# Two of the three operand transposes moved from TensorE and VectorE to transposing DMA

**Profile.** How to read it: one execution, slowest core, us unless ns; L and a number is a source line. 1 busy time by engine, 2 the same in 40 slices (tenths; PEclk the granted TensorE clock), 3 DMA queues, 4 the chain that set the end, 5 groups by cost and what they waited for, 6 DMA issues and landing times.

```text
span 2470.5 us, 38140 instructions; the slowest of 8 cores (2466.6 to 2470.5 us)
## 1 busy us (share of the span) xinstructions
PE 1827.7 (74%) x13436; PEld 932.7 (38%) x13436; DVE 638.0 (26%) x1646; ACT 1048.0 (42%) x1701; POOL 419.7 (17%) x297
## 2 busy tenths in 40 slices
PE   0157787978778697877868787777878777787875
PEld 0124443434334343434434443443434433343432
DVE  1111314031331403132231313223131322313132
ACT  2214445353444445344444444444443444444343
POOL 0011102031220303121030312103021210302112
PEclk9987887979888797988879797887979888797987
DMA  6520100101010000101000010101001010100000
GB/s 196 146 71 1 52 9 22 40 27 44 18 52 10 27 35 27 43 18 52 10 31 30 27 43 18 52 10 61 9 19 44 18 52 10 60 9 18 9 18 35
DMA packets 29376, 90.81 MB, mean 37 GB/s; under 512 B 7682, under 2 KB 7682, under 8 KB 29188
## 3 DMA queue, kind: packets, MB, share of 16 engines
q1 hardware_dynamic: 19972, 54.81, 6.8%
q0 software_dynamic: 9216, 33.56, 3.4%
HBM read 54.81 MB, written 33.55 MB: 36 GB/s over the span
## 4 chain that ended last, share of the span: by engine, by line
PE 62%; ACT 15%; DVE 11%; issue 5%; DMA 4%; ACTq 1%; DVEq 1%; SPq 1%; POOL 0%; POOLq 0%
PE p L656 19%; PE p L486 13%; PE p L393 12%; PE p L677 9%; ACT ep L740 8%; DVE y L452 4%; ACT aofm L542 3%; PE ps L424 3%; PE u L820 3%; ACT outb L579 2%; PE u L776 2%; DVE y L512 2%; DVE xfm L643 2%; PE p L473 1%; ACT cols L557 1%
## 5 line engine op out<-in xcount | busy, mean ns | idle before, releaser
L542 ACT ACTIVATE aofm<-y 128x1024 bf16<-128x1024 f32 x128 | 135.3, 1057 | 545.9 <-DVE y L452 395.8
L757 DVE TENSOR_TENSOR ep<-ep,m 128x2048 bf16<-128x2048 bf16 x64 | 88.0, 1374 | 1075.3 <-ACT ep L740 921.9
L524 POOL DMA_DIRECT2D out<-outb x64 | 36.7, 573 | 1782.2 <-DVE x2fm L413 1735.6
L719 PE MATMUL ps<-qfm,kfm 64*128 64x128 bf16 x1792 | 172.2, 253 | 221.1 <-ACT ep L740 217.5
L486 PE MATMUL p<-wt,x2fm 128*128 128x512 bf16 x1024 | 334.0, 500 | 0.0
L740 ACT ACTIVATE ep<-ps 128x512 bf16<-128x512 f32 x496 | 296.1, 597 | 83.0 <-PE ps L719 8.4
L656 PE MATMUL p<-xfm,wq 128*128 128x512 bf16 x1024 | 249.3, 409 | 91.2 <-DVE xfm L643 91.2
L393 PE MATMUL p<-wo,aofm 128*128 128x512 bf16 x1024 | 308.7, 469 | 0.0
L656 PE MATMUL p<-xfm,wk 128*128 128x512 bf16 x1024 | 223.6, 379 | 0.0
L677 PE MATMUL p<-wv,xfm 128*128 128x512 bf16 x1024 | 223.6, 379 | 0.0
L719 PEld LDWEIGHTS ps<-qfm,kfm 64*128 64x128 bf16 x1792 | 106.9, 107 | 269.8 <-issue 265.0
(11 more groups left out here) (84 smaller groups left out, 1743.5 us busy)
## 6 DMA issues: line engine op xcount, KB each, us to landing
x_sb<-x SPq DMA_DIRECT2D x16, 2048.0 KB, 8.7
out<-outb POOLq DMA_DIRECT2D x64, 512.0 KB, 2.9
y<-Wq SPq DMA_DIRECT2D x8, 512.0 KB, 3.9
y<-Wk SPq DMA_DIRECT2D x8, 512.0 KB, 3.9
y<-Wv SPq DMA_DIRECT2D x8, 512.0 KB, 4.3
y<-Wo SPq DMA_DIRECT2D x8, 512.0 KB, 4.5
y<-Wf SPq DMA_DIRECT2D x8, 512.0 KB, 4.7
y<-Vr SPq DMA_DIRECT2D x8, 16.0 KB, 2.1
```

What stands on the lines that cost most here:

```text
L542: tok = kb.emit("ac", lambda e: e.activation(aofm[:].rearrange("p c f -> p (c f)"), ybuf[:], AF.Square, accum_out=cols[:, C_VAR:C_VAR + 1] ...
L719: e.matmul(b[:, r:r + 128], ks, qs, start=True, stop=True))
L757: tok = kb.emit("ve", lambda e, epc=ep_cur: e.tensor_tensor(out=epc, in0=epc, in1=m01[:].unsqueeze(1).broadcast_to([128, 16, 128]), op=ALU ...
```

**Timings so far.**

| | before |
|---|---|
| time, median of 2 runs | 2475.64 us (2474.44 to 2476.84) |
| profiled execution: time, span of its slowest core | 2472.47 us, 2470.5 us |
| spans of the 8 cores | 2466.6 to 2470.5 us |
| TensorE matmul busy | 1827.7 us (74%), 13436 instructions |
| ScalarE busy | 1048.0 us (42%) |
| VectorE busy | 638.0 us (26%) |
| GpSimd busy | 419.7 us (17%) |
| granted TensorE clock, mean by core | 0.85 |
| chain that ended last | PE 62%, ACT 15%, DVE 11%, issue 5%, DMA 4% |
| in it, the copies into `xfm` (L643) | 2% |
| transposes of `xb` on TensorE (L634) | x512, 32.8 us |
| transposes of `x2b` on TensorE (L407) | x512, 39.5 us |
| wait of TensorE for `xfm` before the q matmuls (L656) | 91.2 us |

**Reference program.**

```python
q, k, v = x @ Wq + bq, x @ Wk + bk, x @ Wv + bv        # x: (16, 4096, 1024), 16 heads of 64
# windows of 128 tokens; each looks at itself (causal) and at the window before
dots = einsum('bwie,bwje->bwij', q, k_own_and_previous) * 64 ** -0.5
attn = softmax(where(masked, mask_value, dots))
x = layernorm(x + (attn @ v) @ Wo + bo)
x = layernorm(x + x @ W.T + b + (x @ V_r) @ C.T)
```

**Modification.** The TensorE transposes of `xb` and `x2b` and the VectorE copies behind them are taken out. In their place the SP queue issues one transposing DMA for each 128x128 block, 8 per window for either tensor, from SBUF to SBUF. Those of `xb` follow the casts (third turn of a group). Those of `x2b` are issued after the first norm, in the turn that computes it, so one turn earlier than the TensorE transposes stood. All are in one queue, in program order. The transposes of `ao` stay as they were.

```diff
--- before.py
+++ after.py
@@ -34,7 +34,7 @@
         self.ops = {e: [] for e in ENGS}
         self.cnt = {"pe": 0, "ac": 0, "ve": 0, "gp": 0,
                     "di0": 0, "di1": 0, "dx0": 0, "dx1": 0, "dc": 0,
-                    "do0": 0, "do1": 0}
+                    "do0": 0, "do1": 0, "dt0": 0, "dt1": 0}
         self.hwm = {}
 
     def emit(self, eng, fn, waits=(), inc=None, n=1):
@@ -186,7 +186,8 @@
     sem_ve = ctx.enter_context(nc.semaphore("sem_ve"))
     sem_gp = ctx.enter_context(nc.semaphore("sem_gp"))
     dma_sems = {k: ctx.enter_context(nc.semaphore(f"sem_{k}"))
-                for k in ("di0", "di1", "dx0", "dx1", "dc", "do0", "do1")}
+                for k in ("di0", "di1", "dx0", "dx1", "dc", "do0", "do1",
+                          "dt0", "dt1")}
     sems = {"pe": sem_pe, "ac": sem_ac, "ve": sem_ve, "gp": sem_gp, **dma_sems}
     block = ctx.enter_context(nc.Block())
 
@@ -401,21 +402,17 @@
 
         def post_X(gi):
             pw = gi % 2
-            u0bf = u0[:].bitcast(BF16)
             x2b_r = R[f"x2b_{pw}"]
             x2fm_r = R[f"x2fm_{pw}"]
-            fns = [(lambda e, c=c, pw=pw: e.transpose(
-                u0bf[0:128, c * 128:(c + 1) * 128],
-                x2b[:, pw, c * 128:(c + 1) * 128], ident[:])) for c in range(NCH)]
-            tok = kb.group("pe", fns, waits=x2b_r.rd() + R["u0"].wr(), inc="pe")
+            xw = x2b_r.rd() + x2fm_r.wr()
+            for c in range(NCH):
+                tok = kb.emit("sy", lambda e, c=c, pw=pw: e.dma_start_transpose(
+                    x2fm[:, pw, c, :],
+                    x2b[:, pw, c * 128:(c + 1) * 128]),
+                    waits=xw, inc="dt1", n=16)
+                xw = []
             x2b_r.did_rd(tok)
-            R["u0"].did_wr(tok)
-            tok = kb.emit("ve", lambda e, pw=pw: e.tensor_copy(
-                out=x2fm[:, pw], in_=u0bf[0:128, 0:1024].rearrange(
-                    "p (c f) -> p c f", c=NCH)),
-                waits=R["u0"].rd() + x2fm_r.wr(), inc="ve")
-            R["u0"].did_rd(tok)
-            x2fm_r.did_wr(tok)
+            x2fm_r.did_wr(("dt1", kb.cnt["dt1"]))
 
         def post_XR(gi):
             pw = gi % 2
@@ -598,6 +595,15 @@
                               waits=R[f"x{parc}"].rd() + xres.wr(), inc="gp")
                 R[f"x{parc}"].did_rd(tok)
                 xres.did_wr(tok)
+                xw = R["xfm"].wr() if w2 == 0 else []
+                for c in range(NCH):
+                    tok = kb.emit("sy", lambda e, w2=w2, c=c: e.dma_start_transpose(
+                        xfm[:, c, w2 * W:(w2 + 1) * W],
+                        xb[:, w2, c * 128:(c + 1) * 128]),
+                        waits=xres.rd() + xw, inc="dt0", n=16)
+                    xw = []
+                xres.did_rd(tok)
+            R["xfm"].did_wr(("dt0", kb.cnt["dt0"]))
 
         for gi in (range(NW + 2) if PHASE >= 1 else []):
             att = gi < NW
@@ -609,7 +615,6 @@
                 post_A1(gi - 1)
                 pre_B(gi - 1)
             if gi - 2 >= 0 and PHASE >= 4:
-                post_X(gi - 2)
                 pre_C2(gi - 2)
 
             if att and wt_ == 0:
@@ -627,27 +632,6 @@
                     R["vprev"].did_wr(tok)
                     R["v"].did_rd(tok)
 
-                for w2 in range(STW):
-                    xres = R[f"xb{w2}"]
-                    bank, bres = ps[w2], R[f"s{w2}"]
-                    bbf = bank[:].bitcast(BF16)
-                    fns = [(lambda e, c=c, bb=bbf, s=w2: e.transpose(
-                        bb[0:128, c * 128:(c + 1) * 128],
-                        xb[:, s, c * 128:(c + 1) * 128], ident[:]))
-                        for c in range(NCH)]
-                    tok = kb.group("pe", fns,
-                                   waits=xres.rd() + bres.wr() + R["ident"].rd(),
-                                   inc="pe")
-                    xres.did_rd(tok)
-                    bres.did_wr(tok)
-                    tok = kb.emit("ve", lambda e, w2=w2, bb=bbf: e.tensor_copy(
-                        out=xfm[:, :, w2 * W:(w2 + 1) * W],
-                        in_=bb[0:128, 0:1024].rearrange("p (c f) -> p c f", c=NCH)),
-                        waits=bres.rd() + (R["xfm"].wr() if w2 == 0 else []),
-                        inc="ve")
-                    bres.did_rd(tok)
-                    if w2 == STW - 1:
-                        R["xfm"].did_wr(tok)
                 for dst, wmat, bias, dres in [(qfm, wq, bqc, R["qfm"]),
                                               (kfm, wk, bkc, R["kfm"])]:
                     for co in range(NCH):
@@ -790,6 +774,7 @@
             if gi - 1 >= 0 and gi - 1 < NW and PHASE >= 4:
                 post_B1(gi - 1)
                 post_B2(gi - 1)
+                post_X(gi - 1)
             if gi - 2 >= 0 and PHASE >= 4:
                 post_CORR(gi - 2)
 
```

**Predicted.** The prediction took TensorE and the order of work behind it to bound the kernel. Its terms were 2476 - 110 (group starts) + 30 (first group) + 380 (stalls), about 2775 us, range 2385 to 3250 us.

**After the run.** The edit cost 17.5% of the run time.

The changed kernel takes 2909.41 us (median of 11 runs) against 2474.27 us for the kernel before (10 runs): ratio 1.1752, 95% interval 1.174 to 1.1765, so 435 us or 17.5% slower. Medians in this document are over all executions; ratios leave out those in which one die ran at a lower clock than the other. The profiled execution spans 2903.5 us, against 2470.5 us before.

The account below looks back on a forecast made before the run.

Parts of the forecast that it names:

- The removed work gains only at a group's start, about 7 us each: At group starts TensorE's q matmuls begin about 7 us earlier, 110 us over 16 groups; in ordinary turns next to nothing.
- The 32 and 8 DMAs have 20.7 us from the first cast to the use of `x2b`, and TensorE stalls once in each of 15 groups: In a group's third turn SP gets 40 transposing DMAs in 20.7 us, 0.52 us each; TensorE stalls about 25 us.
- Each DMA takes 1.1 us, so the stall is 25 us and 380 us in all: On the SP queue: 40 DMAs take 44 us plus some 2 us landing; 15 stalls of about 25 us, 380 us.
- at 0.8 us a DMA: Cheaper case on the SP queue: stalls of 13 us each and a kernel time near 2580 us.
- Other turns have 11.4 us of slack for their 8 DMAs and do not stall: Outside the burst, 11.4 us lie between x2b's end and its use; this slack is gone only at 1.6 us a DMA.
- First group, 30 us: At the kernel's start nothing hides the first group's 32 transposes of xb, adding 30 us.
- The strongest way to the other side: SP transposes leave every 0.47 us, the burst fits 20.7 us, all group gains stay: 2385 us; faster by over 2%: 0.29.

**Why the prediction was right, and where its sizes were off.**

**Main cause.** The kernel became 17.5% slower (2474.27 to 2909.41 us) because each transposing DMA of a 128x128 block holds the SP queue for 1.2 to 1.3 us, and in every group of four windows but the last 8 urgent ones (`x2b`, the result of the first norm) stand behind 32 others (`xb`, the input of the next group) in that queue. They take 41.69 us to issue in the group read. TensorE waits 26.9 to 33.0 us for the transposed `x2b` in each of 15 groups, 458.4 us together, and 501.1 us over the run with the small waits. With the same 1024 DMAs in another order, the 32 spread in eights between the others, the wait was 67.4 us and the kernel took 2461.55 us (span 2456.4 us, against 2470.5 before the change and 2903.5 after it). With one DMA for eight blocks it took 2348.04 us (span 2348.2). With `x2b` alone or `xb` alone moved to DMA the span grew by 83 and by 39 us, and by 433 us with both. Traffic is not the cause: in the spread version the queue moved the same 88.50 MB. Nor is the clock by itself: the mean granted clock is 0.79 in the changed kernel, 0.84 in the spread one and 0.85 before, and it is 0.50 in the stall read.

**The removed work gains only at a group's start, about 7 us each: right.** The forecast took there 1.95 us of transposes and 5.96 us of waiting for their copies. In the version with one DMA for eight blocks, where hardly a DMA wait is left, a group is 7.9 us shorter than before. (The forecast let this stretch begin where TensorE leaves the `ao` transposes; in the row those of `x2b` stand between, 0.44 us that the change drops too.) In ordinary turns the dropped 0.45 us of transposes turned into waiting: 4.13 us before ScalarE's exponentials let TensorE on became 4.58. One detail was wrong: ScalarE was not in time for the first q banks, and TensorE waits 1.8 to 2.0 us for it. It costs next to nothing: the first 16 q matmuls now take 3.6 us, the full-clock time, and the granted clock of the q matmuls is 1.00 where it was 0.89 behind the idle stretch. All 64 took 15.62 us then, and now take 15.9 to 16.1 with the wait.

**The 32 and 8 DMAs have 20.7 us from the first cast to the use of `x2b`, and TensorE stalls once in each of 15 groups: right, in place and number.** The stall is at the low-rank matmuls of the group's fourth turn. The share of each DMA was put at 20.7 / 40 = 0.52 us, which leaves no time to land; with the 2.3 us measured it is 0.46.

**Each DMA takes 1.1 us, so the stall is 25 us and 380 us in all: the mis-sized term.** The median on the queue was 1.20 us and the burst ran at 1.30. 32 at 1.30 and 8 at 1.23 us and 2.3 us of landing are 53.8 us, less the 20.7 us of room 33 us, as in the group read; the mean of the 15 stalls is 30.6 us. The estimate had no row of its own: the only price at hand was 0.47 us for a plain small DMA, and the factor to put on it was a guess of "a little over twice" where 2.6 to 2.8 was true. It was multiplied by 40, so 0.1 us moves the time by 4 us a group, 60 us in all.

**Where the 134 us between the forecast 2775 and the measured 2909 us lie.** The stalls are 78 us of them, 458 for 380. Some 37 us are gain that did not stay: a group is longer by 26.1 us with a stall of 30.6, so it gains 4.5 us where 7 had been put, since its other turns became longer by waits for `x2fm` and by the clock. About 13 us are the end of the kernel, which the forecast left out, and the first group has the rest. The misses lie nearly all on one side, so the central figure owes nothing to errors that cancel. But the range, 2385 to 3250 us, was wide enough for any price from the plain 0.47 to 1.6 us a DMA, and to lie inside it proves little. (One sum is off: at 0.8 us a DMA the forecast's own terms give about 2596 us, not 2580. Nothing rests on it.)

**Other turns have 11.4 us of slack for their 8 DMAs and do not stall: nearly.** 8 DMAs took 9.8 us and 2.3 us to land, 12.1 us. In the changed kernel 17 such turns wait, 1.0 us each in the mean and 2.6 at most. In the last two turns, where no scores of a further window fill the time, TensorE waits 8.5 and 11.6 us; there the VectorE copy had cost it 4.6 and 4.2 us. With `x2b` alone moved to DMA the waits for it came to 73.4 us and the span was 83 us over the one before, where 16 us had been expected.

**First group, 30 us: right.** Nothing hides its 32 DMAs (40.33 us of issue); the first q matmul starts at 192.6 us, 164.0 before. With 4 DMAs in their place it starts at 160.4.

**The strongest way to the other side was the plain rate of 0.47 us a DMA, for 2385 us.** The rate did not come, but the mechanism behind it did, by another road: with an eighth of the instructions the burst fits into its room and the kernel is 5% faster (span 2348.2 against 2470.5 us). What was missing in the reasoning was to ask whether the price is for the instruction or for the data. The changed kernel pays 1.2 us for 32 KB, and the same 1.2 us would have bought 256 KB. The Trainium skill, "DMA: Bandwidth & Descriptors", section "Rules for kernel authors", points the same way: many small transfers are to be joined into one large one, and under 64 KB mostly overhead is paid. The runs agree: 32 KB and 256 KB both cost 1.2 us of queue. The Trainium skill, "Advanced Engine Details and Errata", section "DMA Advanced Topics", says that TRN2's transposing DMAs are as fast as regular ones. That does not hold for their issue here, 1.2 us against 0.43 to 0.47 us; the rate of the data itself no run here measured.

**What to carry to other kernels.**

Before work is moved from an engine to a DMA queue, count the DMAs between two deadlines and multiply by the time that one holds the queue: with 20.7 us, 2.3 of them for the last to land, and 40 DMAs, each may take 0.46 us. A queue in program order makes urgent transfers wait for patient ones, so a burst is spread or put behind, and above all made of few instructions: one DMA for eight blocks turned 17.5% slower into 5% faster. Two halves of a change that cost 83 and 39 us alone cost 433 us together when they shared a queue.

**What the runs showed of the hardware.**

- On the SP queue a transposing DMA took 1.20 us (median) for 128x128 bf16 and 1.22 us for 128x1024; plain small ones took 0.43 us, one every 0.47 us. From issue to landing it was 2.3 us for one block and 3.1 us for eight, so the other seven blocks added 0.8 us. In bursts of 32 the small ones took 1.26 to 1.35 us each.
- While TensorE stood idle for 32.47 us the granted clock was 0.50 (1.2 of 2.4 GHz), and in the stretch behind it 0.82. The 16 output matmuls that came next took 5.67 us, where they take 3.63 us at the full clock and 4.81 us at that place in the kernel before. But the 16 matmuls with `wt` behind them took 3.62 us, where they take 5.30 us before. So what a stall costs afterwards is small. From the low-rank matmuls to the q matmuls took 14.1 to 15.3 us after 7 of the 15 stalls and 17.7 to 18.2 us after 8, in the mean 16.5; with one DMA for eight blocks and no stall it is 15.4 to 15.6 us:

```profile
1482.60:1515.07 32.47, 0.00 (x1) 0.03 (x1) 1.23 (x1) 1.81 (x4) 1.91 (x1) 0.50 0.12 26
1515.07:1529.35 14.28, 12.46 (x106) 6.37 (x107) 4.19 (x13) 3.89 (x7) 0.00 (x0) 0.82 0.00 0
```

(Windows of the changed kernel: stretch and its length, busy us of PE, PEld, DVE, ACT and POOL with their counts, granted clock, DMA share, GB/s.)

- The clock does not simply rise with less idling. In the version with one DMA for eight blocks the q, k and v matmuls ran at 1.00 (0.96 before) and the turn after them at 0.89, but the next turn was granted 0.70 and took 26.13 us, where a turn of before takes 23.8 us at 0.79. The changed kernel has such turns too (26.41 us at 0.69, from 1432.65 us), and so has the one with `x2b` alone by DMA (26.80 us at 0.69). Over the run the clock was 0.86 (0.85 before). What sets such a turn was not tested.
